# ScalarE's order in the last superstep but one of a relational graph layer: the turned-h copies ahead of the last ahead chunk

## What was changed

In the superstep before the last (`after < SG`), ScalarE's three copies of the turned h of the last node tiles now stand directly behind the clear in `shift`, and the fourth chunk of its ahead copies (32 columns) stands behind them. Before, the three copies stood behind that chunk. The instructions are the same, and the loop over the other supersteps is unchanged.

```diff
@@ superstep(s, after) of ScalarE
                 if after > GT:
                     stage_half(s, GT, SG, after)
                 shift(s)
+                if after < SG:
+                    for q, rows in LAST_TILES:
+                        act_copy_h(act, q, last_of(q), rows)
                 copy_ahead(s, 3, CHUNKS)
@@ behind the last superstep call
                 superstep(S_LAST - 1, LAST_G)
 
-                for q, rows in LAST_TILES:
-                    act_copy_h(act, q, last_of(q), rows)
                 for tiles in (PAIR, LAST_TILES[2:]):
                     for q, rows in tiles:
                         act_gelu(act, q, last_of(q), rows)
```

## The computation

```python
h = relu(layernorm(x))
W = einsum('rb,bio->rio', comp, basis)            # 4 bases
msgs = einsum('ni,rio->nro', h, W)[src, edge_type]
agg = segment_sum(msgs, dst, N)                   # edges are sorted by dst
g = gelu(agg + h @ loop_w + h_bias + h)           # exact gelu
out = x + layernorm(g) * ln_gamma + ln_beta
```

## The kernel as it stood

| | |
|---|---|
| time before | 1860.64 us, median of 3 (1860.57 to 1860.68) |
| profiled execution | 1861.05 us, span 1859.3 us |
| granted TensorE clock, mean | 0.838 |
| POOL busy | 1388.3 us (75%) |
| ACT busy | 1333.3 us (72%) |
| PE busy | 1300.4 us (70%) |
| DVE busy | 1289.5 us (69%) |

### Profiler output for the unedited kernel

How to read it: one execution, slowest core, us unless ns; L and a number is a source line. 1 busy time by engine, 2 the same in 40 slices (tenths; PEclk the granted TensorE clock), 3 DMA queues, 4 the chain that set the end, 5 groups by cost and what they waited for, 6 DMA issues and landing times.

```text
span 1859.3 us, 54263 instructions
## 1 busy us (share of the span) xinstructions
PE 1300.4 (70%) x8021; PEld 1196.2 (64%) x8021; DVE 1289.5 (69%) x8514; ACT 1333.3 (72%) x10140; POOL 1388.3 (75%) x1485
## 2 busy tenths in 40 slices
PE   2387777667676677786776767777757677767676
PEld 1376666667666666676766766667657666667566
DVE  6983147677677786776776766767767767767673
ACT  4753328887787777877778777777787777777783
POOL 7777777777777777777777777777777777777773
PEclk7697788888889898887887988978888789788888
DMA  9734734444434444434444444344344444443442
GB/s 332 262 107 140 211 114 117 125 117 118 125 116 117 124 115 119 125 109 125 116 117 125 116 118 125 114 118 123 109 125 117 117 124 116 117 125 108 126 118 68
DMA packets 113717, 239.69 MB, mean 129 GB/s; under 512 B 30013, under 2 KB 64586, under 8 KB 113432
## 3 DMA queue, kind: packets, MB, share of 16 engines
q0 software_dynamic: 70208, 191.76, 35.8%
q1 hardware_dynamic: 41964, 39.07, 6.8%
q10 hardware_dynamic: 1260, 6.40, 0.8%
HBM read 224.31 MB, written 12.81 MB: 128 GB/s over the span
## 4 chain that ended last, share of the span: by engine, by line
POOL 51%; issue 23%; DVE 7%; PE 6%; ACT 6%; DVEq 3%; DMA 2%; ACTq 1%; POOLq 1%; SPq 0%
POOL gath L641 51%; DVE early L1387 5%; PE p_sum L760 4%; ACT early L1004 2%; DVEq L1372 2%; ACT dstT L1004 2%; DMA early<-h_table 1%; PE p_out L710 1%; DMA gath<-h_table,src_now 1%; ACTq L996 1%; DVE M L1253 1%; PE p_out L774 1%; POOL hT L641 1%; ACT L893 0%; DVE acc L1352 0%
## 5 line engine op out<-in xcount | busy, mean ns | idle before, releaser
L641 POOL DMA_INDIRECT gath<-h_table,src_now x1397 | 1322.4, 947 | 425.9 <-issue 420.1
L760 PE MATMUL p_sum<-M,gath 128*128 128x128 f32 x6400 | 962.0, 320 | 360.1 <-DMA gath<-h_table,src_now 217.4
L760 PEld LDWEIGHTS p_sum<-M,gath 128*128 128x128 f32 x6400 | 930.0, 233 | 392.9 <-issue 289.2
L1004 ACT COPY early<-hT 128x2 f32 x6848 | 671.6, 190 | 189.7 <-issue 187.8
L1387 DVE TENSOR_TENSOR early<-hT,p_wide 128x2 f32<-128x2 f32 x6848 | 518.0, 152 | 41.8 <-issue 39.5
L1352 DVE TENSOR_TENSOR acc<-acc,p_sum 128x256 f32 x269 | 113.0, 420 | 383.7 <-issue 190.6
L1004 ACT COPY dstT<-hT 128x2 f32 x2688 | 262.3, 190 | 101.1 <-issue 101.0
L1253 DVE TENSOR_TENSOR M<-here,p_wide 128x768 f32<-128x768 f32 x269 | 255.2, 949 | 69.2 <-issue 63.7
L710 PE MATMUL p_out<-basis_sb,acc 128*128 128x256 f32 (+1 forms) x784 | 183.9, 389 | 10.7 <-DVE acc L1352 10.6
L710 PEld LDWEIGHTS p_out<-basis_sb,acc 128*128 128x128 f32 (+1 forms) x784 | 152.7, 196 | 35.7 <-issue 12.7
L1239 DVE TENSOR_TENSOR here<-dloc,p_wide 128x192 f32<-128x192 f32 x269 | 93.3, 347 | 3.2
(11 more groups left out here) (114 smaller groups left out, 712.6 us busy)
## 6 DMA issues: line engine op xcount, KB each, us to landing
gath<-h_table SPq DMA_DIRECT2D x2688, 1.0 KB
gath<-h_table,src_now POOLq DMA_INDIRECT x1397
hT<-in_x SPq DMA_DIRECT2D x8, 768.0 KB, 10.5
h_table<-hT ACTq DMA_DIRECT2D x8, 768.0 KB, 7.4
x_nt<-in_x SPq DMA_DIRECT2D x48, 128.0 KB
h_nt<-h_table SPq DMA_DIRECT2D x48, 128.0 KB
early<-h_table SPq DMA_DIRECT2D x48, 128.0 KB, 3.4
out<-y_nt SPq DMA_DIRECT2D x48, 128.0 KB
```

Source lines behind the costliest of these rows:

```text
L641: pool.indirect_dma_start(to, None, table, bass.IndirectOffsetOnAxis(ap=index, axis=0)).then_inc(semaphore, 16)
L760: last = nc.tensor.matmul(p_sum[j % MS][:, half * P:(half + 1) * P], rows_at(s, j)[:, t, half * P:(half + 1) * P], M[:, j % MS, t, :, :].r ...
L1004: done = nc.scalar.copy(gT[i][:, :, e:e + 1], hT[:, :, bass.ds(at[k], 1)])
```

## A guess before measuring

TensorE's fixed order in the last superstep was taken to set the end; 3.1 us of wait plus 1.7 us of clock gave 4.8 us less, 1855.8 us; predicted 1855.9 us, range 1855.0 to 1857.8 us.

## On the chip

Change in run time: -0.26%.

The changed kernel took 1856.60 us (median of 9 runs, 1854.10 to 1857.71) against 1860.64 us for the kernel before in the same comparison (1859.65 to 1862.56): 4.0 us less, a ratio of 0.9974 with a 95% interval of 0.9964 to 0.9984. Timed again beside the experiments it took 1856.83 us against 1860.55 us, a ratio of 0.9978 (0.9968 to 0.9987). Faster, by about 0.2%. The nine runs fall in two groups, four at 1854.10 to 1854.82 us and five at 1856.60 to 1857.71 us; the profiled execution, 1856.87 us, is of the second.

A forecast was written before the change was run, and what follows sets the result against it.

The forecast's parts named there:

- The wait: Before node tile 0, last superstep: copies no longer behind the 32-column chunk, TensorE's idleness 4.64 to 1.5 us, 3.1 us gained.
- TensorE carries the gain to the end: From node tile 0 to the last sums the waits run through TensorE with hardly a gap; its gain reaches the end.
- The waits for late gathers: TensorE, now earlier, waits for the last gathered rows, losing the 4.8 us, plus 1.7 us low clock: 1862.3 us; slower, chance 0.02.
- The moved chunk costs nothing: ScalarE's last ahead chunk ends about a microsecond later; its columns are wanted only after node tile 1, over ten microseconds on.
- The clock: In node tile 0, with 1.5 us of idleness, the clock stays up: 1.7 us more; if it falls, 1857.5 us.

The follow-up runs named there:

- the first fillings: Spare 128x128 multiplications on TensorE behind the turns of h: 14 in the changed kernel, 1855.86 us; 32 in the kernel before, 1859.93 us.

## Looking back

### Why the prediction was right about the time and wrong about the clock

**The main cause.** The kernel is faster because TensorE's work on node tile 0 of the last superstep, the first of its three last blocks of nodes, no longer waits on ScalarE behind a chunk of 32 column copies. From the start of ScalarE's last clear (of the end of `acc`) to TensorE's start on node tile 0 it was 5.64 us before and 2.31 us after, 3.33 us less, and the stretch from the clear to the end of the kernel shrank by 3.31 us (38.30 to 34.99). With half of the chunk put ahead of the copies again, the start came at 4.13 us and the kernel took 1858.82 us, between 1856.83 with the copies first and 1860.55 with the copies last. Its interval against the latter, 0.9984 to 1.0003, does not part the two by time alone; the start of node tile 0 does.

**The wait, forecast at 3.1 us: right.** It measured 3.3 us; the rest is the 0.2 us gap in front of the chunk, which went along with it. The Trainium skill, page "ScalarE: Activation LUTs", section "What ACT_TABLE_LOAD costs", gives 186 ns plus 0.833 ns per element for an ACTIVATE with immediate scale and bias, and an overlap of about 93 ns between neighbours. The traces come near to this for these plain copies of two elements a partition: a median of 190 ns each over the whole kernel, and 32 of them in 3.12 us, 98 ns apiece.

**TensorE carries the gain to the end: right.** From the start of node tile 0 to the end it was 32.66 us before and 32.68 us after, and the column turn and groups 2 and 3 follow without a pause. The waits for late gathers that were to make the kernel slower, up to 1862.3 us, did not appear.

**The moved chunk costs nothing: right.** Counted from the clear it ended 0.46 us later than before, where about 1 us was forecast. It ended at 1821.26 us, and the column turn that needs its columns started at 1832.40 us with TensorE busy until then.

**The clock, forecast to give 1.7 us more: wrong in both traces of the changed kernel.** The step that failed was that the idleness of TensorE would shrink from 4.64 to 1.5 us and that the clock would then stay up, since one group elsewhere ran at full speed after 1.39 us. The idleness was 2.00 us in one trace and 1.88 us in a second, behind a shorter pause of 0.43 and 0.90 us among the turns of h, and the granted clock fell to 0.50 (1.2 GHz) within node tile 0 both times. Two things were missed. The gap was read from one trace, in which group 0 (the first edges of the last superstep) ran slowly and the turns of h behind it ended 0.99 us after the clear's start; in the two traces of the changed kernel they ended 0.30 and 0.42 us after it, so that the same release left a longer gap. And one row at full speed was taken for a rule, though the same trace has a row against it. TensorE's timeline in the kernel before:

```profile
1725.73 0.41 PE L782 MATMUL p_out<-ident,dstT 128*128 128x128 f32 x2 [1.88 <-DVE gath L1397]
1727.77 5.49 PE L760 MATMUL p_sum<-M,gath 128*128 128x128 f32 x24 [1.62 <-DMA gath<-h_table,src_now]
...
1812.27 4.54 PE L760 MATMUL p_sum<-M,gath 128*128 128x128 f32 x24 [2.34 <-DMA gath<-h_table,src_now]
1816.65 0.78 PE L694 MATMUL p_out<-ident,h_nt 128*128 128x128 f32 x6
```

The group at 1727.77 took 5.49 us at a granted clock of 0.50, where 2.94 is full speed, after 1.62 us of idleness behind 0.41 us of work and a pause of 1.88 us. The last two lines are the slow group 0 and the turns of h.

That idleness there does bring the slow node tile was right in itself. With the gap filled by spare multiplications the clock was 1.00 in node tile 0 in all four kernels so tried, and from its start to the end it was 30.99 to 31.03 us, where the unfilled kernels had 32.66 to 34.32 us. In the kernel before, whose wait the filling left alone, this took the median from 1861.13 to 1858.80 us. In the changed kernel the clock cost 1.66 and 3.30 us in the two traces, but a gain in time from filling is not shown there: with 14 and with 8 spare multiplications, which delayed node tile 0 by 0.48 and 0.52 us, it took 1855.86 and 1856.17 us, 0.9980 and 0.9979 of the kernel before beside it, and unfilled 0.9974 and 0.9978.

**Why the time came out near all the same: in part luck.** Forecast were 1855.9 us and 4.8 us of gain; measured were 1856.6 us and 4.0 us, and 3.7 us in the second comparison. The wait explains 3.3 us; of the clock's 1.7 us neither trace of the changed kernel shows any. The remaining 0.4 to 0.7 us are not settled: executions differ in how much the clock costs (1.66 and 3.30 us in two traces of the same changed kernel) and in the loop ahead of the changed place, where the last clear began anywhere from 1813.94 to 1818.56 us in eight traces of kernels whose work is the same up to there. The interval of the first comparison, 0.9964 to 0.9984, is a gain of 3.0 to 6.7 us, which leaves that much open. Nor is it shown what the clock did in the changed kernel's faster executions: the two traces are of runs of 1856.87 and 1857.46 us, while four of nine runs took 1854.10 to 1854.82 us and four of ten 1855.46 to 1855.99 us.

### What to carry to other kernels

In the tail of a kernel look for the engine whose fixed order sets the end, and at the operation that releases it: if that stands in another engine's queue behind work that is wanted much later, a swap can give back the length of that work, as it did here. Count a recovered clock only if several traces show it kept up over gaps as long as the new one; a gap is the difference of two moments, and both move from one execution to the next. To compare traces of a kernel whose long loop does not repeat exactly, measure from the last common event ahead of the change.

### What the runs showed of the hardware

The same kernel with nearly the same idleness in front of it (2.00 and 1.88 us) lost 1.66 us to the low clock in node tile 0 in one execution and 3.30 us in another. The Trainium skill, page "TensorE: Matmul & The Clock Gate", section "What's actually happening", says that the number of slow multiplications of one kernel changes from run to run with where its start falls; these two traces show such a change late in a kernel. The length of a gap alone did not decide either: ahead of group 0 of the last superstep, gaps of 2.42 and 2.71 us were followed by full speed in two traces (24 records of multiplications in 2.92 us), and gaps of 2.34 and 2.36 us by 4.54 and 4.55 us in three.

In the kernel before, keeping TensorE busy with work that nobody reads paid, as this work ended before the real work was released: 4.2 us of spare multiplications took 2.3 us off the median.

A float32 multiplication of 128x128 by 128x128 is recorded as two, of 118 ns on average at full clock (28 records in 3.31 us for 14). That is why the first fillings ran twice as long as intended.
